# The order of work behind the last scan of a Mamba layer with an FP4 feed-forward

## The edit

It reorders the lists of all four engines behind the last scan, and adds one instruction on ScalarE (a SiLU of four columns of ones) ahead of them. On TensorE the last sums of states, `turn_y` and `out_proj` go ahead of the down products of LAST-2 and of two gate/up products. `x1q_transposed(LAST)` and the gate/up products of LAST go ahead of `down_residual(LAST - 1)` and `t_down`. On GpSimd and VectorE the output of LAST-2 goes behind the statistics of LAST. The lists of GpSimd and VectorE from `t_scale_back(0)` and `t_add_step(0)` on are as they were.

```
 GpSimd
+            x_plus_beta(LAST)
+            t_silu_times_up(0)
+            rsqrt(LAST, 0)
+            t_scale_of_h(0)
+            t_silu_times_up(1)
+            rsqrt(LAST, 1)
             rsqrt(LAST - 2, 2)
-            t_silu_times_up(0)
-            x_plus_beta(LAST)
-            t_silu_times_up(1)
-            t_scale_of_h(0)
             t_scale_of_h(1)
-            rsqrt(LAST, 0)
-            rsqrt(LAST, 1)
             t_scale_back(0)
             scale_of_x1(LAST)
             t_scale_back(1)
             scale_back_x1(LAST)
             rsqrt(LAST - 1, 2)
             t_silu_times_up(2)
...
 ScalarE
+            A.activation(sp_max[:, :], ones[:, 0:CH], ACT.Silu).then_inc(set_act, 1)
+            act.wait_ge(set_act, 4)
             drain_x1qT(LAST - 1)
             t_drain_gate_up(0)
-            t_drain_gate_up(1)
             drain_y(LAST, 0)
             drain_y(LAST, 1)
+            t_drain_gate_up(1)
             t_drain_gate_up(2)
+            t_drain_gate_up(3)
             normalise_out(LAST - 2)
-            t_drain_gate_up(3)
             t_step_of_h(0)
             normalise_x1(LAST)
             t_step_of_h(1)
             step_of_x1(LAST)
-            for c in range(CH):
-                t_drain_hqT(c)
+            t_drain_hqT(0)
+            t_drain_hqT(1)
             drain_x1qT(LAST)
-            for c in range(CH):
-                t_drain_gate_up(CH + c)
+            t_drain_gate_up(CH)
+            t_drain_gate_up(CH + 1)
+            t_drain_hqT(2)
+            t_drain_hqT(3)
+            t_drain_gate_up(CH + 2)
+            t_drain_gate_up(CH + 3)
             normalise_out(LAST - 1)
...
 VectorE
-            stats_out(LAST - 2)
-            token_moments(2)
             gate(LAST, 0)
             gate(LAST, 1)
-            t_amax_of_h(0)
-            t_amax_of_h(1)
             stats_r(LAST)
             token_moments(0)
             centre_r(LAST)
-            t_inverse_h(0)
+            t_amax_of_h(0)
             sum_s(LAST)
             stats_s(LAST)
             token_moments(1)
+            stats_out(LAST - 2)
+            token_moments(2)
+            t_amax_of_h(1)
+            t_inverse_h(0)
+            t_scaled_h(0)
             t_inverse_h(1)
-            t_scaled_h(0)
             t_scaled_h(1)
...
 TensorE
             x1q_transposed(LAST - 1)
-            down(LAST - 2, 0)
             sum_states(TILES - 2, 0)
-            down(LAST - 2, 1)
             sum_states(TILES - 2, 1)
             t_gate_up(0)
-            out_bias(LAST)
-            residual(LAST)
-            t_gate_up(1)
             sum_states(TILES - 1, 0)
             sum_states(TILES - 1, 1)
-            t_gate_up(2)
+            out_bias(LAST)
+            t_gate_up(1)
             turn_y(LAST)
-            t_gate_up(3)
+            residual(LAST)
             out_proj(LAST, 0)
             out_proj(LAST, 1)
-            for c in range(CH):
-                t_hq_transposed(c)
+            down(LAST - 2, 0)
+            down(LAST - 2, 1)
+            t_gate_up(2)
+            t_gate_up(3)
+            t_hq_transposed(0)
+            t_hq_transposed(1)
+            x1q_transposed(LAST)
+            t_gate_up(CH)
+            t_gate_up(CH + 1)
+            t_hq_transposed(2)
+            t_hq_transposed(3)
+            t_gate_up(CH + 2)
+            t_gate_up(CH + 3)
             down_residual(LAST - 1)
             t_down(0)
             t_down(1)
-            x1q_transposed(LAST)
-            for c in range(CH):
-                t_gate_up(CH + c)
```

## What the kernel has to compute

```
def forward(x, ...):                      # x: (4, 1024, 128)
    x_main, z = split(x @ in_proj_w.T + in_proj_b)          # 256 channels each
    xc = silu(causal_conv(x_main, 4 taps) + conv_b)
    B, C, delta = split(xc @ x_proj_w.T + x_proj_b); delta = softplus(delta)
    h = exp(A * delta) * h + delta * B * xc                 # scan over time, 16 states
    y = sum_n(h * C) + D * xc
    y = (y * silu(z)) @ out_proj_w.T + out_proj_b
    x1 = layernorm(x + layernorm(y + x) * gamma + beta)
    gate, up = fp4(x1) @ fp4(w_gate).T, fp4(x1) @ fp4(w_up).T   # fp4: blocks of 16, scale amax/6
    h2 = silu(gate) * up                                     # 352 wide
    return layernorm(x1 + fp4(h2) @ fp4(w_down).T)
```

## Where the time went without the edit

| what | value |
|---|---|
| median of 3 runs | 657.39 us (656.99 to 658.1) |
| profiled execution | 657.68 us, span 656.0 us |
| last scan ends | 591.33 us |
| last product of h and C (GpSimd) | 591.48 to 593.83 us |
| last turn_y, TensorE | 601.96 to 603.05 us |
| normalise_x1(LAST), ScalarE | 615.06 to 616.71 us |
| busy share of the span | PE 92%, DVE 72%, ACT 58%, POOL 75% |

### Profiler output for the unedited kernel

How to read it: one execution, slowest core, us unless ns; L and a number is a source line. 1 busy time by engine, 2 the same in 40 slices (tenths; PEclk the granted TensorE clock), 3 DMA queues, 4 the chain that set the end, 5 groups by cost and what they waited for, 6 DMA issues and landing times.

```text
span 656.0 us, 11013 instructions
## 1 busy us (share of the span) xinstructions
PE 603.3 (92%) x4272; PEld 503.5 (77%) x4272; DVE 472.2 (72%) x705; ACT 381.4 (58%) x645; POOL 488.8 (75%) x362
## 2 busy tenths in 40 slices
PE   6799999999999999999999999999997899889164
PEld 3468887987888887978798888979797789786143
DVE  3499878678569866897669856896669856992833
ACT  2666464846584748747584848656693547234242
POOL 1266878687769975998869975997869977995433
PEclk9899999999999999999999999999999999999597
DMA  3612311222104210332022210321021211000000
GB/s 93 247 43 68 94 68 65 84 83 79 65 19 145 81 65 16 107 105 87 28 80 85 81 65 18 138 90 65 17 83 64 81 65 33 1 1 17 0 16 16
DMA packets 24546, 43.65 MB, mean 67 GB/s; under 512 B 5570, under 2 KB 19374, under 8 KB 20398
## 3 DMA queue, kind: packets, MB, share of 16 engines
q1 hardware_dynamic: 24494, 42.96, 19.5%
HBM read 40.58 MB, written 2.37 MB: 65 GB/s over the span
## 4 chain that ended last, share of the span: by engine, by line
PE 67%; POOL 13%; issue 8%; DVE 7%; DMA 3%; ACT 2%; SPq 0%; POOLq 0%; ACTq 0%; DVEq 0%
PE dbx_ps L1349 25%; PE y_ps L1372 10%; POOL hc L487 6%; PE f_ps L1268 5%; PE gr_ps L1421 4%; PE f_ps L1451 2%; DVE hs L991 2%; PE y_ps L1365 2%; POOL ff_h L531 2%; PE f_ps L1314 2%; DMA dt_dram<-dt_tok 1%; PE f_ps L1303 1%; PE gr_ps L1402 1%; DMA dt_rep<-dt_dram 1%; PE gr_ps L1389 1%
## 5 line engine op out<-in xcount | busy, mean ns | idle before, releaser
L487 POOL TENSOR_TENSOR hc<-hs,C_rep 128x1024 f32<-128x1024 f32 x128 | 303.3, 2372 | 94.9 <-DVE hs L991 56.7
L1349 PEld LDWEIGHTS dbx_ps<-sel_B,x_tok 128*128 128x128 f32 x2048 | 254.9, 192 | 62.8 <-issue 35.6
L1349 PE MATMUL dbx_ps<-sel_B,x_tok 128*128 128x128 f32 x2048 | 275.7, 278 | 11.1 <-DVE hs L991 9.7
L991 DVE TENSOR_TENSOR_SCAN hs<-dA,h_last,dbx_ps 128x512 f32<-128x512 f32 x128 | 162.6, 1273 | 65.5 <-PE dbx_ps L1349 62.4
L991 DVE TENSOR_TENSOR_SCAN hs<-dA,dbx_ps 128x512 f32<-128x512 f32 x128 | 155.2, 1214 | 64.1 <-PE dbx_ps L1349 61.4
L692 ACT ACTIVATE dA<-dt_rep,A_neg 128x512 f32<-128x512 f32 x256 | 172.4, 715 | 48.7 <-DVE hs L991 28.0
L1372 PE MATMUL y_ps<-ident,hc 128*128 128x128 f32 x1024 | 145.8, 273 | 0.2 <-POOL hc L487 0.2
L1372 PEld LDWEIGHTS y_ps<-ident,hc 128*128 128x128 f32 x1024 | 118.6, 141 | 1.3 <-POOL hc L487 0.6
L476 POOL TENSOR_SCALAR_AFFINE_SELECT sel_B<-Bdt_tok 128x2048 f32<-128x2048 f32 x32 | 65.1, 2036 | 0.1
L1268 PE MATMUL f_ps<-xT,conv_wT 128*128 128x512 f32 x112 | 57.9, 603 | 0.0
L732 ACT ACTIVATE ff_q<-gr_ps 128x352 f32<-128x352 f32 x24 | 11.1, 463 | 52.6 <-PE gr_ps L1421 52.6
(11 more groups left out here) (239 smaller groups left out, 738.7 us busy)
## 6 DMA issues: line engine op xcount, KB each, us to landing
C_rep<-C_dram SPq DMA_DIRECT2D x32, 1024.0 KB, 4.7
x_front<-in_L_attn_x_dram SPq DMA_DIRECT2D x8, 256.0 KB, 2.8
x_epi<-in_L_attn_x_dram SPq DMA_DIRECT2D x8, 256.0 KB, 2.9
dt_rep<-dt_dram SPq DMA_DIRECT2D x7, 256.0 KB, 4.9
out_dram<-out_sb SPq DMA_DIRECT2D x7, 256.0 KB, 2.3
hs<-in_L_attn_in_proj_w_dram SPq DMA_DIRECT2D x1, 256.0 KB, 2.9
C_dram<-ssm_rows SPq DMA_DIRECT2D x8, 32.0 KB, 2.6
out_dram<-out_sb SPq DMA_DIRECT2D x2, 128.0 KB, 1.8
```

Source lines behind the costliest of these rows:

```text
L487: G.tensor_tensor(hc[:, j % HC_RING, :, :], hs[:, j % H_RING, :].rearrange("p (m t) -> p m t", m=BLKS), C_rep[:, n:n + 1, :].broadcast_to( ...
L991: V.tensor_tensor_scan(h, dA[:, j % DA_RING, m, :], dbx_ps[:, m, :], first, ALU.mult, ALU.add)\
L1349: last = T.matmul(dbx_ps[:, m, c * P:(c + 1) * P], x_tok[:, g % 2, c, m * P:(m + 1) * P], sel_B[:, j // GROUP % SEL_RING, n % GROUP * CH + ...
```

## Expected

The prediction took the end to be set by one chain through all four compute engines, each executing its list in order. The SiLU product of pair 2 starting 6.6 later gave 657.39 + 6.6 = 664.0 us, 660.8 to 666.0 in 8 of 10 cases.

## On the chip

The kernel now needs 1.0% more time.

| | before | changed |
|---|---|---|
| median of 6 runs | 657.7 us (656.99 to 659.66) | 664.66 us (663.49 to 666.32) |
| ratio to before, 95% interval | 1 | 1.0105 (1.0085 to 1.0124) |
| profiled execution, its span | 657.68 us, 656.0 us | 664.25 us, 662.5 us |

What follows compares the result with a forecast made beforehand.

Steps and rivals of the forecast that it cites:

- out_proj would start 4.7 us earlier: TensorE behind the last scan: out_proj, started at 604.42 before, was put near 599.7, a lead of 4.7 us.
- This lead would be spent before x1 is transposed: GpSimd and ScalarE ahead of normalise_x1: older work holds x1 up, its codes come at about 623.8, before 623.11.
- The second part would hold the loss: TensorE's order reversed from x1's codes on: down products end at about 636.5 instead of 628.59, SiLU product 6.6 us later.
- The block from x1's codes to the end of the down products: TensorE: x1's transposes and four gate/up products, 6.3 us, then transposes of h and down products, 6.45 us.
- 6.6 was summed: GpSimd: SiLU product of pair 2 begins 6.6 us later, and all behind it is one chain to the last store.
- 639.9 was predicted: GpSimd: the older output's rsqrt, still ahead of pair 2's SiLU product, ends at 639.9 instead of 631.96.

## Looking back

### Why the prediction was right

The kernel took 664.66 us where 664.0 was predicted (660.8 to 666.0), 7.0 us above before. **The main cause**: the change made TensorE do x1's transposes and four gate/up products of the newest half (LAST) ahead of the older half's down products (LAST - 1), but left VectorE's and GpSimd's lists with the older half's statistics and rsqrt ahead of the newest half's first SiLU product (pair 2). The down products ended 9.1 us later against the last scan (46.4 us behind it in place of 37.3), VectorE and GpSimd stood 15 us at their heads, and the SiLU product, from which it is 22.7 us to the end in both kernels, began 7.7 us later (49.69 in place of 41.95). With TensorE's list as changed and that order turned round on GpSimd, VectorE and ScalarE too, the kernel took 655.69 us beside 658.13 for the kernel before, 0.4% below it (ratio 0.9961, 0.995 to 0.9973). So the new order on TensorE is not the loss by itself; the loss is the pair of it and the unturned lists.

Below, the second part of the reordering is x1's transposes and the gate/up products of LAST, with their drains, going ahead of the down products of LAST - 1; the first part is all the rest of the change.

- *out_proj would start 4.7 us earlier.* Right: 4.6 us against the last scan.
- *This lead would be spent before x1 is transposed, and x1's codes would come 0.7 us later (623.8 in place of 623.11).* Right: 32.5 us behind the scan in place of 31.8. The prediction named what would stand in the way, and gave no sum for the 0.7. The rsqrt of x1 was still 3.6 us early (20.1 in place of 23.6); then the rsqrt of the older output, that of LAST - 2 (610.25 to 612.19), its normalisation (1.50 us) and a step of h (0.77 us) stood ahead of normalise_x1, which started 0.5 us later than before. With the rsqrt and the normalisation of the older output moved behind x1's, in the kernel with only the first part of the reordering, normalise_x1 started 3.2 us earlier and the time fell from 658.99 to 655.66 us. The other loss, x1's rsqrt at 608.22 behind a SiLU product that waited for the late gate/up halves though its moments were there at 606.28 (605.90 + 0.38), is read from the trace and was not tried.
- *The second part would hold the loss.* Right: with the second part alone the kernel took 663.65 us, beside 658.13 for the kernel before; with the first part alone it took 658.99 us (ratio 1.0008, 0.9995 to 1.0021).
- *The block from x1's codes to the end of the down products would take 12.75 us (6.3 + 6.45).* This term was too small: it took 13.87 us. The prediction took the 6.3 us of x1's transposes and gate/up products from a stretch at full clock, and now they came first, behind idle time: TensorE had idled for 12.2 us ahead of the transposes of pair 0 and then 3.3 us more ahead of x1's, and its granted clock was 0.50, its level of 1.2 GHz, from 618 to 630. The two gate/up products at the start of the block took 2.71 and 2.55 us, at full clock 1.35; the down products got back some of it, since it was now they that ran at full clock (2.84 us in place of 3.40). In the kernel with the second part alone the clock came up one product earlier, and the same block took 12.55 us. The windows of the changed kernel (stretch, its length, busy time and instructions of PE, PEld, DVE, ACT, POOL, then the granted clock, the share of DMA and its GB/s) show it:

```profile
618.00:622.00 4.00, 1.36 (x6) 0.92 (x5) 3.14 (x5) 1.39 (x3) 2.00 (x3) 0.50 0.00 0
622.00:630.00 8.00, 6.69 (x16) 4.17 (x17) 0.00 (x0) 1.89 (x5) 0.57 (x1) 0.50 0.00 0
630.00:637.00 7.00, 6.45 (x38) 4.94 (x36) 0.51 (x3) 2.75 (x7) 0.00 (x0) 0.99 0.00 0
```

  The Trainium skill, "TensorE: Matmul & The Clock Gate", section "What's actually happening", states two levels, 1.2 GHz after idling and 2.4 GHz in sustained work. The trace agrees: 0.50 and 0.99 above.
- *The predicted 664.0 us.* That it came so close is partly luck: the tail grew by 7.7 us where 6.6 was summed, and in the profile of the changed kernel the last scan ended 1.2 us earlier (590.09 against 591.33). So x1's codes came at 622.58, 1.2 us before the predicted 623.8, the block took 1.1 us more than predicted, and the rsqrt ended at 639.82 where 639.9 was predicted. That lead is not the tail's: it is already whole 130 us ahead of the last scan's end (a product of h and C starts at 461.50 us in place of 462.74), before any reordered instruction. The three other profiled kernels with the first part have one too (the last scan ends at 590.00 to 590.53), the one with the second part alone does not (591.37). With one profile of each, whether it comes with the change or by chance stays open.
- *The early load of SiLU's table* was given no term. It moved a load of 1.28 us from 597.27 to 588.18; before the change ScalarE idled 1.06 us for TensorE right behind the first drain, so the trace gives it little to win. It was not tried alone.

### What to carry to other kernels

When several engines each execute a fixed list, an order is a property of all the lists together. Whoever moves a product later on one engine looks up its consumers, here statistics, rsqrt and normalisation, and moves them later on theirs too, behind the work that now comes first: the same order on TensorE took 664.66 us with the lists unturned and 655.69 us with them turned. The Trainium skill says in "Trainium Architecture — The Big Picture", section "Inside one NeuronCore", that each engine has its own instruction stream and meets the others only at semaphores; the wait of 15.3 us at the head of GpSimd's list is what that costs here. A lead won on one engine (4.6 us at out_proj) is worth what is left of it at the first list where something older still stands ahead.

### What was not expected of the hardware

TensorE's clock decided more than a microsecond of a block that came after idling (13.87 us against 12.55), and not alike in two kernels: behind the same wait of 3.3 us and the same transposes of 1.11 us, the second gate/up product took 2.55 us in the changed kernel and 1.63 us in the one with the second part alone. In the kernel with all lists turned, whose TensorE idled 3.25 us ahead of the transposes of h of pair 2 in place of 12.28 us, these took 1.13 us in place of 1.54. One profile of each kernel was read, so how far such times vary between executions of one kernel is not shown.
